# Attention over 32 short sequences: another layout of self-attention's value product, another order in cross-attention

**Trace summary.** One profiled execution on the slowest core, in us unless ns is written; L12 is line 12 of the kernel. 1 busy time (PEld: TensorE's weight loads), 2 busy tenths in 40 slices (PEclk: granted clock), 3 DMA queues, 4 the chain that ended last, 5 costly groups with the idle time before them and its releaser, 6 DMA issues.

```text
span 2465.8 us, 46152 instructions
## 1 busy us (share of the span) xinstructions
PE 2241.6 (91%) x19240; PEld 1911.2 (78%) x19240; DVE 1282.9 (52%) x1855; ACT 1053.9 (43%) x1810; POOL 841.2 (34%) x706
## 2 busy tenths in 40 slices
PE   5999978999699998996988888888799999999998
PEld 5899967877588887885777777776678888888887
DVE  4655537778356554444555555555254334344342
ACT  4343434433155554432455445444444334334432
POOL 1111126776322112432112111111364564554553
PEclk8999989999799898998999999999899999999999
DMA  6333525555533334543111111110453443343341
GB/s 201 122 130 129 153 76 196 219 194 175 204 107 106 106 113 167 221 174 118 38 39 46 39 39 47 39 39 17 172 165 107 131 156 108 126 161 109 105 124 43
DMA packets 107056, 293.55 MB, mean 119 GB/s; under 512 B 14424, under 2 KB 18360, under 8 KB 100216
## 3 DMA queue, kind: packets, MB, share of 16 engines
q1 hardware_dynamic: 86624, 229.63, 28.6%
q0 software_dynamic: 18720, 60.29, 6.6%
q10 hardware_dynamic: 1504, 0.68, 0.1%
HBM read 221.36 MB, written 69.18 MB: 118 GB/s over the span
## 4 chain that ended last, share of the span: by engine, by line
PE 72%; DVE 15%; DMA 4%; issue 4%; ACT 3%; POOL 1%; SPq 1%; POOLq 0%; DVEq 0%; ACTq 0%
PE ps L109 17%; PE ps L110 16%; PE ps L111 16%; DVE e_negmax L1647 4%; PE ps L1123 4%; PE ps L1571 3%; PE ps L1534 3%; DVE f_arena L962 3%; PE ps L1112 2%; DVE r_arena L177 2%; DMA f_arena<-mem_t 2%; PE ps L1553 2%; PE ps L1101 1%; PE ps L1096 1%; PE ps L1085 1%
## 5 line engine op out<-in xcount | busy, mean ns | idle before, releaser
L109 PE MATMUL ps<-r_arena 128*128 128x512 f32 (+6 forms) x2410 | 902.4, 374 | 38.9 <-DVE r_arena L177 17.5
L110 PE MATMUL ps<-r_arena 128*128 128x512 f32 (+6 forms) x2410 | 885.3, 367 | 0.0
L111 PE MATMUL ps<-r_arena 128*128 128x512 f32 (+6 forms) x2410 | 885.1, 367 | 0.0
L177 POOL TENSOR_TENSOR r_arena<-f_arena,r_arena 128x512 fp32r<-128x512 f32 (+1 forms) x438 | 586.5, 1363 | 868.3 <-ACT r_arena L1437 434.6
L109 PEld LDWEIGHTS ps<-r_arena 128*128 128x128 f32 (+2 forms) x2410 | 459.3, 191 | 122.9 <-issue 22.6
L111 PEld LDWEIGHTS ps<-r_arena 128*128 128x128 f32 (+2 forms) x2410 | 457.1, 190 | 65.7
L110 PEld LDWEIGHTS ps<-r_arena 128*128 128x128 f32 (+2 forms) x2410 | 458.1, 190 | 61.6
L199 ACT CAST r_arena<-f_arena 128x512 fp32r<-128x512 f32 x400 | 235.6, 620 | 198.4 <-PE ps L111 134.7
L1647 DVE TENSOR_REDUCE e_negmax<-ps 112x3 f32<-112x1125 f32 (+1 forms) x160 | 225.0, 1406 | 170.2 <-PE ps L1534 169.9
L1456 ACT ACTIVATE f_arena<-ps 125x1792 f32<-125x1792 f32 x96 | 159.9, 1666 | 103.5 <-PE ps L1556 103.5
L1932 DVE SCALAR_TENSOR_TENSOR f_arena<-f_arena,ps 128x512 f32<-128x512 f32 (+1 forms) x88 | 57.4, 653 | 235.1 <-ACT f_arena L1823 235.1
(11 more groups left out here) (193 smaller groups left out, 2732.5 us busy)
## 6 DMA issues: line engine op xcount, KB each, us to landing
f_arena<-weights SPq DMA_DIRECT2D x400, 256.0 KB, 2.9
f_arena<-rows SPq DMA_DIRECT2D x14, 1160.0 KB, 5.3
f_arena<-qk_rows SPq DMA_DIRECT2D x32, 448.0 KB, 3.9
f_arena<-mem_e SPq DMA_DIRECT2D x32, 376.0 KB, 3.0
f_arena<-mem_t SPq DMA_DIRECT2D x16, 750.0 KB, 9.6
f_arena<-mem_n SPq DMA_DIRECT2D x8, 1500.0 KB
h_rows<-f_arena SPq DMA_DIRECT2D x7, 1160.0 KB, 4.2
f_arena<-h_rows SPq DMA_DIRECT2D x7, 1160.0 KB, 5.2
```

Of the source, the lines that this page charges most:

```text
L109: first = pe.matmul(out, w_hi, x_hi, start=start, stop=False)
L110: pe.matmul(out, w_hi, x_lo, start=False, stop=False)
L111: return first, pe.matmul(out, w_lo, x_hi, start=False, stop=stop)
L177: return engine.tensor_tensor(out, source, high.bitcast(F32), ALU.subtract)
```

**Old kernel.**

- median of 3 runs: 2459.17 us (2457.68 to 2463.17)
- profiled execution: 2467.59 us, its span 2465.8 us
- busy over the span: PE, PEld, DVE, ACT, POOL: 91%, 78%, 52%, 43%, 34%
- chain that ended last: PE 72%, DVE 15%, DMA 4%
- self-attention, 640 to 800 us: PE busy, granted clock: 136.21 of 160.00 us, 0.85
- self-attention, 840 to 880 us: PE busy, granted clock: 38.81 of 40.00 us, 0.91
- cross-attention, 1200 to 1500 us: PE busy, granted clock: 266.51 of 300.00 us, 1.00
- DVE on a batch of self-attention: maximum, subtraction, reciprocal, product: 2.02, 2.02, 0.26, 0.69 us

**Computes.**

```python
# self-attention: 16 heads of 32, causal, over the 112 tokens of the sequence
q, k = apply_rotary(q, k, position_ids, l)
ctx = sdpa(q, k, v, causal=True)                  # softmax(q k^T / sqrt(32)) v
attn_out = jnp.where(vm, ctx @ v_dense, ctx @ l_dense)
hidden_states = residual + attn_out
# cross-attention: 16 heads of 16, over 375 context rows of 256
ci = rms_norm(hidden_states, ln_post_cross_w)
cq = heads(ci @ cq_w, NH, CHD)
ck, cv = jnp.split(encoder_outputs @ ckv_w, 2, axis=-1)
cctx = sdpa(cq, heads(ck), heads(cv), causal=False)
hidden_states = hidden_states + cctx @ cdense_w
```

**Patch.** In stage c the value product is turned round. The values of a head (112 x 32) become the weights and the turned probabilities the moving side, four heads writing to four groups of 32 partitions of one bank; banks 6 and 7 alternate between batches. The column of ones is no longer used: DVE sums the exponents itself (`sums`). ScalarE copies the result to SBUF, TensorE turns it back with four transposes (`turn_out`), and DVE multiplies by the reciprocal.

In stage e pieces are moved. `dense` is cut in two and `values` in one chunk and two, each placed between score units. On TensorE keys come first and the second half of the context later, behind the scores of unit 1; the first scores of the next batch stand ahead of the first half of the context. On ScalarE the high parts of keys and queries come before the copy of the raw context, and the first exponents before the memory's high part. On DVE the low parts come before `norm`, and the values before the low part of the context. Semaphores follow; four of keys and queries become two.

```diff
@@ stage c, ScalarE, behind the four copies of probabilities @@
+                    act.wait_ge(c_ctx, s)
+                    act.copy(c_ctx_raw, ps[:, 6 + (s - 1) % 2, 0:NT].rearrange("p (t s) -> p t s", t=KT)).then_inc(c_raw, 1)
...
@@ stage c, TensorE @@
-                    if b:
-                        pe.wait_ge(c_out, b)
-                for h in range(4 * j, 4 * j + 4):
-                    at = (h % 8) * (HD + 1)
-                    last = pe.matmul(ps[0:SEQ, 6 + h // 8, at:at + HD + 1], c_prob_t[:, h, :], c_v[b % 3][:, h, :],
+                    if b >= 2:
+                        pe.wait_ge(c_out, b - 1)
+                for i in range(4):
+                    h = 4 * j + i
+                    last = pe.matmul(ps[HD * i:HD * i + HD, 6 + b % 2, batch(j)], c_v[b % 3][:, h, 0:HD], c_prob_t[:, h, :],
                                      start=True, stop=True)
...
+            def turn_out(b):
+                pe.wait_ge(c_raw, b + 1)
+                for t in range(KT):
+                    last = pe.transpose(ps[0:SEQ, 6 + b % 2, t * P:(t + 1) * P], c_ctx_raw[:, t, :], ident[:])
+                last.then_inc(c_turned, 1)
...
                 if s + 2 < BATCHES:
                     turn_in(s + 2)
+                if s:
+                    turn_out(s - 1)
...
@@ stage c, DVE @@
                 if b >= 2:
                     dve.wait_ge(c_pt, QUADS * (b - 1))
+                    dve.wait_ge(c_summed, b - 1)
...
+            def sums(b):
+                dve.wait_ge(c_exp, b + 1)
+                dve.tensor_reduce(c_sum[:], c_prob[b % 2], AX_X, ALU.add).then_inc(c_summed, 1)
+                dve.wait_ge(c_summed, b + 1)
+                dve.reciprocal(c_rsum[:], c_sum[:]).then_inc(*d_steps.up())
...
                 if s:
+                    sums(s - 1)
                     output(s - 1)
...
@@ stage e, ScalarE @@
             for s in range(BATCHES + 2):
+                if s + 1 < BATCHES:
+                    keys_queries_high(s + 1)
                 if s >= 2:
                     raw(s - 2)
                 if s + 1 < BATCHES:
-                    keys_queries_high(s + 1)
+                    values(s + 1)
                 if s >= 2:
                     act.wait_ge(e_back, s - 1)
                     act.copy(e_c_parts[0], ps[:, 3, 0:CT * SEQ].rearrange("p (t s) -> p t s", t=CT)).then_inc(e_c_hi, 1)
-                if s + 1 < BATCHES:
-                    values(s + 1)
+                if 1 <= s <= BATCHES:
+                    exponents(s - 1, 0)
                 if s + 2 < BATCHES:
                     memory_high(s + 2)
                 if 4 <= s < 4 + RING:
                     ring_high(act, M_F + s - 4)
-                if 1 <= s <= BATCHES:
-                    exponents(s - 1, 0)
...
@@ stage e, TensorE: in keys, then in maximum_turn, then the loop @@
+                if b >= 3:
+                    pe.wait_ge(e_exp, KEY_UNITS * (b - 2))
...
+                if b:
+                    pe.wait_ge(e_exp, KEY_UNITS * b)
...
             for s in range(BATCHES + 2):
-                if s >= 2:
-                    context(s - 2, 1)
-                if 1 <= s <= BATCHES:
-                    maximum_turn(s - 1)
...
                 if s + 1 < BATCHES:
                     keys(s + 1)
+                if 1 <= s <= BATCHES:
+                    maximum_turn(s - 1)
+                if s < BATCHES:
+                    scores(s, 1)
+                if s >= 2:
+                    context(s - 2, 1)
+                if s + 1 < BATCHES:
+                    values(s + 1, range(1))
                 if s >= 2:
                     turn(s - 2)
-                if s < BATCHES:
-                    scores(s, 1)
                 if s + 1 < BATCHES:
-                    values(s + 1)
+                    values(s + 1, range(1, NKC))
                 if s >= 2:
                     back(s - 2)
...
                 if 1 <= s <= BATCHES:
                     scores_by_key(s - 1, 0)
                 if s >= 2:
-                    dense(s - 2)
+                    dense(s - 2, 0)
                 if s < BATCHES:
                     scores(s, 3)
+                if s >= 2:
+                    dense(s - 2, 1)
                 if 1 <= s <= BATCHES:
                     scores_by_key(s - 1, 1)
                 if s < BATCHES:
                     scores(s, 4)
                 if 1 <= s <= BATCHES:
                     scores_by_key(s - 1, 2)
-                    context(s - 1, 0)
                 if s + 1 < BATCHES:
                     scores(s + 1, 0)
+                if 1 <= s <= BATCHES:
+                    context(s - 1, 0)
@@ stage e, DVE @@
-                if s >= 2:
-                    norm(s - 2)
                 if s < BATCHES:
                     maximum(s, 1)
                 if s + 1 < BATCHES:
                     keys_queries_low(s + 1)
                 if s >= 2:
+                    norm(s - 2)
+                if s + 1 < BATCHES:
+                    values(s + 1)
+                if s >= 2:
                     dve.wait_ge(e_c_hi, s - 1)
                     low(dve, e_c_parts[1], ps[:, 3, 0:CT * SEQ].rearrange("p (t s) -> p t s", t=CT), e_c_parts[0]).then_inc(
                         e_c_lo, 1)
-                if s + 1 < BATCHES:
-                    values(s + 1)
```

More of the change, by code:

```diff
@@ L164, in build_xattn @@
         t_ss, t_rstd = sb("t_ss", [P, 2, TB]), sb("t_rstd", [P, 2, TB])
-        c_max, c_rsum = sb("c_max", [SEQ, HEADS]), sb("c_rsum", [SEQ, HEADS])
+        c_max, c_sum, c_rsum = (sb(f"c_{n}", [SEQ, HEADS]) for n in ("max", "sum", "rsum"))
         e_negmax, e_rsum = sb("e_negmax", [SEQ, 2, HEADS]), sb("e_rsum", [SEQ, HEADS])
@@ L989, in build_xattn @@
             "c_tq", "c_tk", "c_q", "c_k", "c_s", "c_shifted", "c_exp"))
-        c_pt, c_pt_made, c_ctx, c_out = (sem(n) for n in ("c_pt", "c_pt_made", "c_ctx", "c_out"))
+        c_pt, c_pt_made, c_ctx, c_raw, c_turned, c_out, c_summed = (sem(n) for n in (
+            "c_pt", "c_pt_made", "c_ctx", "c_raw", "c_turned", "c_out", "c_summed"))
         c_scattered = [sem(f"c_scattered{i}") for i in range(2)]
@@ L995, in build_xattn @@
         c_prob = [fv(10496 + 1792 * i, (HEADS, SEQ), SEQ) for i in range(2)]
-        c_prob_t = fv(14080, (HEADS, SEQ), SEQ)
+        c_prob_t, c_ctx_raw = fv(14080, (HEADS, SEQ), SEQ), fv(15872, (KT, SEQ))
         c_tok = [fv(16320 + 512 * i, (DIM,), SEQ) for i in range(2)]
@@ L1156, in shift @@
                                   ALU.subtract).then_inc(c_shifted, 1)
+            def sums(b):
[3 more added lines that the diff above has]
+                dve.reciprocal(c_rsum[:], c_sum[:]).then_inc(*d_steps.up())
             def output(b):
-                dve.wait_ge(c_ctx, b + 1)
-                now = ps[0:SEQ, 6:8, 0:8 * (HD + 1)].rearrange("p n (h d) -> p n h d", h=8)
-                dve.reciprocal(c_rsum[:].rearrange("p (n h) -> p n h", n=2), now[:, :, :, HD]).then_inc(*d_steps.up())
                 dve.wait_ge(*d_steps.now())
+                dve.wait_ge(c_turned, b + 1)
                 if b >= 2:
                     dve.wait_ge(c_scattered[b % 2], 16 * (b // 2))
-                dve.tensor_tensor(c_tok[b % 2].rearrange("p (n h d) -> p n h d", n=2, h=8), now[:, :, :, 0:HD],
-                                  c_rsum[:].rearrange("p (n h) -> p n h", n=2).unsqueeze(3).to_broadcast([SEQ, 2, 8, HD]),
-                                  ALU.mult).then_inc(c_out, 1)
+                dve.tensor_tensor(c_tok[b % 2].rearrange("p (h d) -> p h d", h=HEADS),
+                                  ps[0:SEQ, 6 + b % 2, :].rearrange("p (h d) -> p h d", h=HEADS),
+                                  c_rsum[:].unsqueeze(2).to_broadcast([SEQ, HEADS, HD]), ALU.mult).then_inc(c_out, 1)
             for s in range(BATCHES + 1):
@@ L1365, in build_xattn @@
         e_m_loaded, e_cq_loaded = ([sem(f"e_{n}_loaded{i}") for i in range(2)] for n in ("m", "cq"))
-        e_m_hi, e_m_lo, e_k, e_v, e_k_hi, e_k_lo, e_v_act, e_v_dve, e_q_hi, e_q_lo = (sem(n) for n in (
-            "e_m_hi", "e_m_lo", "e_k", "e_v", "e_k_hi", "e_k_lo", "e_v_act", "e_v_dve", "e_q_hi", "e_q_lo"))
+        e_m_hi, e_m_lo, e_k, e_v, e_kq_hi, e_kq_lo, e_v_act, e_v_dve = (sem(n) for n in (
+            "e_m_hi", "e_m_lo", "e_k", "e_v", "e_kq_hi", "e_kq_lo", "e_v_act", "e_v_dve"))
         e_s, e_maxed, e_mx, e_mxt, e_mxt_made, e_st, e_exp, e_ctx, e_raw, e_turned, e_normed, e_back = (sem(n) for n in (
@@ L1435, in memory_high @@
                 if b >= 2:
-                    act.wait_ge(e_v, b - 1)
+                    act.wait_ge(e_v, 2 * (b - 1))
                 act.copy(e_m_parts[b % 2][0], e_m[b % 2]).then_inc(e_m_hi, 1)
@@ L1440, in keys_queries_high @@
                 act.wait_ge(e_k, b + 1)
-                act.copy(e_k_parts[b % 3][0], ps[:, 4:6, 0:CEVEN]).then_inc(e_k_hi, 1)
+                act.copy(e_k_parts[b % 3][0], ps[:, 4:6, 0:CEVEN]).then_inc(e_kq_hi, 1)
                 hi = e_q_parts[b % 3][0].rearrange("p (t x) s -> p t x s", t=CT)
```

(40 more changed lines are left out.)

**Outcome.** The edit saved 2.8% of the run time.

The kernel after takes 2394.31 us (median of 10 runs, 2389.46 to 2397.31), the kernel before 2461.84 us in the same comparison. The ratio, estimated over the ten runs of each, is 0.9715, 95% interval 0.9698 to 0.9732. The medians are 67.5 us apart, the profiled spans, 2465.8 and 2395.3 us, 70.5 us. The maxima that DVE takes in the two stages mark where that lies.

What follows compares the result with a forecast made beforehand. Self-attention was taken as bound by TensorE before and DVE after, 35 us less; cross-attention, where TensorE waits, gave 32 us less. Together 67 us less, 2393 us, range 2362 to 2432.

Steps and rivals of the forecast that it cites:

- the batch after: Self-attention: DVE needs 7.0 us a batch, with handshakes and ScalarE's copies 7.1 to 8.0, taken as 7.4; 35 us less.
- The shorter product: Self-attention on TensorE: the context product's 32 instructions fall from 3.3 us a batch to about 0.9.
- The strongest way to the other side: Self-attention: TensorE, waiting for DVE, gets a lower clock, batch 9.3 us; new cross-attention waits eat that gain; 2485 us, slower 0.07.
- the earlier keys and values: Cross-attention: early values and keys ahead take away TensorE's wait for the copied values, 0.7 us a batch.
- the swap: Cross-attention: context product and next batch's first scores change places, removing the wait for the last maximum, 0.36 us a batch.
- the cut in dense: Cross-attention: the second half of dense, moved, takes away TensorE's wait for the third maximum, 0.56 us a batch.
- a loss of 0.56 at the exponents: Cross-attention: only scores remain between second and third group of exponents, so the wait of 0.43 us grows to about 1.0.

**Why the prediction was right, and where its terms were off.**

The measured outcome, 2.8% less time, has two causes. Self-attention takes 43.2 us less: TensorE, with its value product the largest piece, set the pace before and ran at the lower clock level for part of 13 batches, while now DVE sets a shorter pace and the clock stays up. Cross-attention takes 30.7 us less, mainly because TensorE no longer waits for the copied values (11.8 us in 300 before, none now). The predicted 2393 us came close to the measured 2394.31 us, but partly by luck: self-attention gave 8 us more than forecast, the end of the kernel lost 4 us that were not, and the spans of the traces, 70.5 us apart, differ by 3 us more than the medians. The forecast's own sums are rounded, too: 1.05 us in 32 batches are 33.6 and not 32, and 67 off 2459.17 leave 2392, slips that change nothing here.

**Self-attention: the step was sound, the size too small.** The prediction had TensorE as the limit before, a shorter product, and DVE, which takes over the sum, as the limit after; it gave 35 us, from a batch of 8.5 us to one of 7.4 in each of 32. Both limits were read rightly. These are the chains of waits over 40 us of self-attention, by share of the stretch, first of the kernel before:

```profile
by line: PE ps L1123 35.2%; PE ps L1112 18.1%; PE ps L1085 13.7%; PE ps L1096 13.1%; PE ps L1101 12.5%; ACT f_arena L1062 6.8%; issue 0.8%
```

and of the kernel after:

```profile
by line: DVE c_max L1161 30.4%; DVE f_arena L1166 30.4%; DVE c_sum L1172 29.1%; DVE f_arena L1181 6.2%; DVE c_rsum L1174 4.0%; issue 3.9%
```

Before, all but ScalarE's copies (L1062) is TensorE's, and the old product (L1123) is the largest piece; now every instruction is DVE's. The second bank for the product is no part of the gain, since TensorE did not wait before the old product (0.0 us before 723 instructions). The term that was mis-sized is the batch after. The prediction added 0.4 us to DVE's 7.0 us of work for the waits of the engines on each other, and there is next to nothing of the kind: DVE sits idle for 0.1 us a batch, its operations overlap a little at their ends, and a batch takes 6.93 us, not 7.4. In 30 batches that is 14 us. Some 4 us go the other way because the batch before took 8.38 us on average and not 8.5, and 2 to 3 us because the forecast counted 32 batches and the first two did not get shorter. The shorter product was mis-sized as well, without consequence: its 32 instructions take 1.49 us (0.40 and 1.09) and not 0.9, but TensorE is no longer the limit.

**What the prediction did not see is the clock.** The batches before took 7.70 and 9.32 us in turn. The prediction averaged them to 8.5 us, so the cost of the long batches stands inside its sum, and it took for granted, without a reason, that they go; the lower clock it named only as a risk of the change. It was a cost of the kernel before. TensorE before the change, by windows of one long batch (length, PE busy, granted clock): the product, then the turning of queries and keys, then the causal mask.

```profile
714.00:716.30 2.30, 2.30 (x27) 1.00 0.00 1
716.40:717.80 1.40, 1.40 (x10) 0.50 0.19 26
717.90:719.50 1.60, 1.60 (x6) 0.50 1.00 362
```

Behind the old product TensorE runs at half of its full clock, the lower of its two levels, for some 3 us. Between the second and the last maximum lie 30 batches before the change: 13 of 9.32 us, 16 of 7.70 and one of 6.93. At 1.62 us each the 13 long batches cost 21 us; the step from 7.70 to 6.93 us gives the other 22 to 23.

That the lower clock was not a matter of TensorE being the limit is shown by a run with the new product issued three times: DVE waited for TensorE before each of the 32 maxima, and the clock stayed at 1.00 with batches of 7.89 to 8.34 us (one execution, 2429.02 us). And that it was not mainly DVE's new work that evened the batches out is shown by the old kernel with DVE's sum added: long batches remained, 9 instead of 13, and the time was that of the kernel before (ratio 0.9998, 0.9977 to 1.0018). So these runs put the end of the long batches down to the new program of TensorE. The strongest way to the other side, a clock that falls because TensorE waits for DVE, did not come about; the clock rose. No run has the new form of the product without the four transposes behind it, so which of the two keeps the clock up, and what in the old product makes it fall, is not settled.

The Trainium skill, in "TensorEngine Tiling (Array Packing)", section "When to Use Tiling", advises for a moving side of 32 columns to swap the two operands and to use four column tiles; its section "Theoretical Speedup" puts the gain at up to four times. Here the moving side had 33 columns, one of them of ones, and the 24 instructions went from 2.46 to 1.09 us, 2.3 times. Its section "PSUM Bottleneck" says that copying out of PSUM may then become the limit. This trace shows something else: DVE is the limit, busy 187.21 of 190 us, but the work that it gained is the sum of the exponents, which lie in SBUF; the new copy out of PSUM is on ScalarE and takes 0.54 us.

**DVE's sum is not an expensive price.** Without the sum the kernel after took 2390.8 us; the batch fell from 6.93 us only to between 6.72 and 7.00 us, although 2.01 us of DVE's work were gone. No DVE instruction is then left in the chain of waits; its largest pieces are TensorE's turning of the probabilities (24.3%) and ScalarE's exponentials (20.1%) and copies (14.9%). The loop that these two engines make is nearly as long as DVE's, so the limit only passes on to them.

**Cross-attention: the sum was right, its split was not.** The prediction gave 32 us and the stage returned 30.7. It named three gains of 0.7, 0.36 and 0.56 us a batch, for the earlier keys and values, for the swap of the context product and the next batch's first scores, and for the cut in dense, and a loss of 0.56 at the exponents. In the kernel after, the three waits are gone and the fourth has grown from 6.8 to 20.2 us in 300, which is 1.18 us a batch where 1.0 was forecast. But the gains do not add up move by move. With dense, the output product, in one piece again and the swap undone a typical batch takes 17.64 us, against 18.49 before, so what stays in place, the earlier keys and values above all, holds 0.85 us a batch. TensorE's waits in 300 us are then those of the kernel before but for one: 9.6 us before the scores (before 9.0), 5.0 before the context product (5.9), 7.9 for the exponents (6.8), and none for the copied values (11.8).

The term that was mis-sized is the swap, 0.36 us a batch. With it undone alone TensorE still does not wait before the context product (0.0 us), and the ratio to the kernel before stays at 0.9715. With dense in one piece alone the ratio is 0.9722, and there is no such wait either. So either move is enough to remove that wait. Only with both undone does the wait come back; the typical batch then grows by 0.15 us and the ratio to 0.9756 (0.9728 to 0.9785), some 10 us, of which part goes with two batches of 19.2 us at a granted clock of 0.50 and 0.53.

**A loss that was not forecast.** From the last maximum of cross-attention to the end the kernel after takes 4.2 us more. Until the last store of the stage starts it is 27.8 us instead of 24.0. With no next batch to interleave, the last context product took 4.67 us instead of 3.25, at a granted clock of 0.53 in that stretch instead of 0.67, and the six products of dense behind it took 0.63 us each, the first 0.77, where they had taken 0.39 to 0.48.

**What to carry to other kernels.**

Read the batch times one by one before averaging: here two lengths in turn came from a clock that fell in every second batch, and the average hid it. When a piece of work moves from the limiting engine to an idle one, price the stage by the new engine's busy time (here a margin of 0.4 us on 7.0 was too much), and look whether the other loops are already of that length. In cross-attention the removed waits came back in part at the next link, 20.2 us for the exponents instead of 6.8, and two moves that each seemed worth a gain covered for one another, so undo moves alone and together before a gain is put down to one of them.

**What the runs showed of the hardware.**

The granted clock of TensorE fell although TensorE was hardly idle: it was busy 184.74 of 190 us in the stretch where the mean clock was 0.90. The kernel after left it more idle, busy 176.27 of 190 us, and was granted 1.00. A product with 33 moving columns on 112 columns of weights ran ahead of the falls, at 0.10 us an instruction. The Trainium skill, in "TensorE: Matmul & The Clock Gate", Part 1, names an idle engine as what brings the lower level. This trace shows it behind a stretch that counts as wholly busy in the records (2.30 of 2.30 us), so here the profile's busy time did not tell the clock.
